# Graph network kernel: superblocks of 28 quads instead of 26, dense products a superblock ahead, and superblock sums added in four steps

### What is the reference?

```python
h = relu(layernorm(x))                       # 12500 nodes x 128
h = h @ lin_w.T + lin_b
for i in range(3):
    m = h @ weight[i]
    agg = segment_sum(m[src], dst, 12500)    # 212500 edges, sorted by dst
    h = gru_cell(agg, h, w_ih, w_hh, b_ih, b_hh)   # r, z, n gates of 128
return x + h
```

### Which lines change?

`SQ` goes from 26 to 28 with `DQ` still 12, so the 212500 edges are padded to 15 superblocks (420 quads) instead of 16 (416 quads). A superblock has 16 gathered quads, eight steps instead of seven. In layers 1 and 2 the dense products run 98 blocks (one superblock) ahead: 70 blocks at the end of the layer before, 28 ahead of the layer's first step, and the rest spread evenly over the steps instead of 14 a step. A superblock's twelve sums are added three at a time in four successive steps, and a tile's gate products wait only for the superblock sums that the tile needs. One bound on the plan's lowest node is new.

```diff
-SQ = 26
+SQ = 28
-LEAD = 5
+HEAD = 28
+LEAD = 98
+FINISH = 3
+ADD_GROUPS = 4
+    def own_blocks(layer, s, lead):
+        first = NB * DENSE0[layer]
+        count = NB * len(DENSE_OF[layer])
+        if s < DENSE_FROM[layer]:
+            return first + lead
+        steps = STEPS[layer] - DENSE_FROM[layer] - (FINISH if lead else 0)
+        return first + lead + min(-(-(count - lead) * (s + 1 - DENSE_FROM[layer]) // steps), count - lead)
+
+    def needed_quads(layer, t):
+        last = min(NQ, int(bound(t)) + 1) - 1
+        return DQ * max(DENSE0[layer] + last // SQ - DENSE_OF[layer][0] + 1, DENSE0[layer])
...
     def ready_after(layer, t):
...
-        dense = begun + GSB - 1 - (LEAD if layer else 0)
+        lead, spread = (LEAD, ADD_GROUPS - 1) if layer else (0, 0)
+        blocks = NB * (DENSE0[layer] + i + 1)
+        dense = next(s for s in range(-1, STEPS[layer]) if own_blocks(layer, s, lead) >= blocks) + spread
...
     def dense_blocks(ahead):
...
+            lead = LEAD if ahead and layer else 0
+            end = NB * (DENSE0[layer] + len(DENSE_OF[layer]))
+            if lead:
+                at[layer, -1] = range(d, d + HEAD)
+                d += HEAD
...
+                now = own_blocks(layer, s, lead)
...
+                    now = min(now, end + LEAD - HEAD)
+                at[layer, s] = range(d, max(d, now))
+                d = max(d, now)
...
     def units_and_sums(blocks_at, ahead):
...
-                    summed[d // NB] = where
+                    groups = ADD_GROUPS if ahead and where[0] else 1
+                    for g in range(groups):
+                        summed.setdefault((where[0], where[1] + g), []).append(
+                            (d // NB, range(g * DQ // groups, (g + 1) * DQ // groups)))
...
     (gate_products)
-                if dense_done(summed, layer, s):
-                    pe.wait_ge(s_dadd, dense_done(summed, layer, s))
+                quads = dense_done(summed, layer, s) if general else needed_quads(layer, t)
+                if quads:
+                    pe.wait_ge(s_dadd, quads)
...
-            def add_superblock(layer, kg, s):
+            def add_superblock(layer, kg, quads, s):
                 k = DENSE_OF[0][kg] if kg < KD else (kg - KD) % NSB
-                dve.wait_ge(s_dense, UN * SLICES * (kg + 1))
+                if quads[0] == 0:
+                    dve.wait_ge(s_dense, UN * SLICES * (kg + 1))
+                if layer:
+                    dve.wait_ge(s_zero, NT * layer)
                 dve.wait_ge(s_add, added(layer, s + 1))
-                for half in range(2):
-                    count = DQ // 2
-                    values = lows_of(SQ * k + half * count, count)
...
+                for part in (quads[:len(quads) // 2], quads[len(quads) // 2:]) if len(quads) > 6 else (quads,):
+                    values = lows_of(SQ * k + part[0], len(part))
...
     (VectorE, end of a step)
+                    for kg, quads in summed.get((layer, s), ()):
+                        add_superblock(layer, kg, quads, s)
```

More of the change, by code:

```diff
@@ L110, in gated_graph_layers @@
     STEP_BLOCKS = 2 * HB
-    assert NB == GSB * STEP_BLOCKS and UBUF * HB == STEP_BLOCKS
+    assert UBUF * HB == STEP_BLOCKS
     def bound(t):
         return NQ / NODES * TN * (t + 1) + MARGIN
+    def own_blocks(layer, s, lead):
[8 more added lines that the diff above has]
+        return DQ * max(DENSE0[layer] + last // SQ - DENSE_OF[layer][0] + 1, DENSE0[layer])
     def ready_after(layer, t):
@@ L149, in dense_blocks @@
         at, d = {}, 0
-        ends = [NB * (DENSE0[layer] + len(DENSE_OF[layer])) for layer in range(LAYERS)]
         for layer in range(LAYERS):
-            for s in all_steps(layer, TILES_AT[layer]):
[L153 to L167, removed]
+            lead = LEAD if ahead and layer else 0
[3 more added lines that the diff above has]
+                d += HEAD
+                assert d == NB * DENSE0[layer] + lead
+            step_of = {t: step for step, t in TILES_AT[layer].items()}
+            for s in all_steps(layer, TILES_AT[layer]):
+                now = own_blocks(layer, s, lead)
+                if ahead and layer < LAYERS - 1 and now == end and s >= STEPS[layer] - FINISH:
+                    parts = 0
+                    while parts < PARTS - 2 and s >= step_of[2 * HB * P * (parts + 2) // TN - 1] + TAIL_SPARE:
+                        parts += 1
+                    now = min(max(d, end) + STEP_BLOCKS, max(d, end + parts * 2 * HB))
+                    now = min(now, end + LEAD - HEAD)
+                at[layer, s] = range(d, max(d, now))
+                d = max(d, now)
+        assert d == NB * (DENSE0[-1] + NSB)
         return at
@@ L188, in gated_graph_layers @@
     AHEAD, BEHIND = dense_blocks(True), dense_blocks(False)
[L189 to L193, removed]
     def added(layer, s):
@@ L198, in dense_done @@
     def dense_done(summed, layer, s):
-        return DQ * sum(1 for where in summed.values() if where < (layer, s))
+        return sum(len(quads) for where, adds in summed.items() for _, quads in adds if where < (layer, s))
+    for layer in range(LAYERS):
+        for s, t in TILES_AT[layer].items():
+            assert needed_quads(layer, t) <= dense_done(units_and_sums(AHEAD, True)[1], layer, s)
     with ExitStack() as ctx:
@@ L698, in layer_steps @@
             def layer_steps(layer, tiles_at, units):
+                for w in units.get((layer, -1), ()):
+                    widen(w)
                 for s in all_steps(layer, tiles_at):
@@ L881, in layer_steps @@
                 _, summed = units_and_sums(blocks_at, wide is None)
+                for d in blocks_at.get((layer, -1), ()):
+                    dense_block(d)
                 for s in all_steps(layer, tiles_at):
@@ L971, in _ @@
             dve.wait_ge(s_dst, 4)
-            nc.vector.tensor_scalar(lowest, allext[:, 1, :], -1.0, None, ALU.mult).then_inc(s_plan, 1)
+            nc.vector.tensor_scalar(lowest, allext[:, 1, :], -1.0, float(NODES - 1), ALU.mult, ALU.min
+                                    ).then_inc(s_plan, 1)
             nc.vector.tensor_tensor(span, allext[0:1, 0, :], allext[0:1, 1, :], ALU.add).then_inc(s_plan, 1)
@@ L1144, in add_step @@
                     nc.vector.tensor_tensor(cols, cols, window(n, h), ALU.add).then_inc(s_add, 1)
-            def add_superblock(layer, kg, s):
+            def add_superblock(layer, kg, quads, s):
                 k = DENSE_OF[0][kg] if kg < KD else (kg - KD) % NSB
-                dve.wait_ge(s_dense, UN * SLICES * (kg + 1))
+                if quads[0] == 0:
+                    dve.wait_ge(s_dense, UN * SLICES * (kg + 1))
+                if layer:
+                    dve.wait_ge(s_zero, NT * layer)
                 dve.wait_ge(s_add, added(layer, s + 1))
-                for half in range(2):
-                    count = DQ // 2
-                    values = lows_of(SQ * k + half * count, count)
-                    for j in range(count):
-                        q = half * count + j
-                        cols = aggT[:, bass.ds(values[j], W)]
+                for part in (quads[:len(quads) // 2], quads[len(quads) // 2:]) if len(quads) > 6 else (quads,):
+                    values = lows_of(SQ * k + part[0], len(part))
+                    for low, q in zip(values, part):
+                        cols = aggT[:, bass.ds(low, W)]
                         if kg or q:
@@ L1260, in layer_steps @@
                 units, summed = units_and_sums(blocks_at, wide is None)
+                for w in units.get((layer, -1), ()):
+                    split(w)
+                for kg, quads in summed.get((layer, -1), ()):
+                    add_superblock(layer, kg, quads, -1)
                 for s in all_steps(layer, tiles_at):
@@ L1278, in layer_steps @@
                         gate_n(layer * NT + tiles_at[s])
-                    ended = [kg for kg, where in summed.items() if where == (layer, s)]
                     for w in units.get((layer, s), ()):
-                        while ended and UN * SLICES * (ended[0] + 1) <= w - UBUF * UN:
-                            add_superblock(layer, ended.pop(0), s)
                         split(w)
-                    for kg in ended:
-                        add_superblock(layer, kg, s)
+                    for kg, quads in summed.get((layer, s), ()):
+                        add_superblock(layer, kg, quads, s)
             with dve.If(general < 1):
```

### Where does the old version spend its time?

One profiled execution on the slowest core, in us unless ns is written; L12 is line 12 of the kernel. 1 busy time (PEld: TensorE's weight loads), 2 busy tenths in 40 slices (PEclk: granted clock), 3 DMA queues, 4 the chain that ended last, 5 costly groups with the idle time before them and its releaser, 6 DMA issues.

```text
span 5195.2 us, 76481 instructions
## 1 busy us (share of the span) xinstructions
PE 3644.5 (70%) x24940; PEld 2903.4 (56%) x24941; DVE 2730.3 (53%) x7740; ACT 2652.0 (51%) x3881; POOL 3183.0 (61%) x3230
## 2 busy tenths in 40 slices
PE   5266677777676677774777777776747777677776
PEld 3144454455444466674666666665646666566665
DVE  7244444444444455563555555555535555555554
ACT  4055555555555455563555555555535555455553
POOL 4666666666666666635666666666456666666665
PEclk8588788787878788887888888888878888888887
DMA  7366666666666776675666666666756666666664
GB/s 250 81 190 191 185 190 190 187 190 191 188 188 190 211 248 203 217 235 170 224 204 214 221 217 212 200 217 215 226 163 213 204 211 203 202 199 210 205 215 133
DMA packets 782768, 1039.47 MB, mean 200 GB/s; under 512 B 91560, under 2 KB 656936, under 8 KB 782376
## 3 DMA queue, kind: packets, MB, share of 16 engines
q1 hardware_dynamic: 515064, 645.79, 38.0%
q0 software_dynamic: 152064, 311.63, 22.0%
q10 hardware_dynamic: 115248, 77.10, 4.7%
HBM read 783.68 MB, written 250.48 MB: 199 GB/s over the span
## 4 chain that ended last, share of the span: by engine, by line
PE 46%; issue 17%; DVE 14%; another core or an unknown queue 14%; ACT 5%; DVEq 2%; DMA 1%; POOL 1%; ACTq 0%; SPq 0%; POOLq 0%
PE psum L841 20%; PE psum L823 14%; PE psum L796 4%; DVE message_halves L1257 4%; PE psum L808 4%; DVE message_halves L1255 4%; ACT wide_counts L666 2%; DVEq L1110 2%; DVE aggT L1158 1%; ACT messages_region L689 1%; PE psum L766 1%; PE psum L768 1%; PE psum L767 1%; PE psum L779 1%
## 5 line engine op out<-in xcount | busy, mean ns | idle before, releaser
L549 POOL DMA_INDIRECT ring_region<-messages,edge_src x3168 | 3129.0, 988 | 1916.5 <-issue 1137.8
L666 ACT CAST wide_counts<-messages_region 128x864 fp32r<-128x864 f16 (+1 forms) x1596 | 1550.5, 1031 | 937.4 <-remote 557.2
L841 PE MATMUL psum<-wide_counts,message_halves 128*128 128x432 f32 x7448 | 1771.3, 392 | 144.0 <-issue 128.4
L841 PEld LDWEIGHTS psum<-wide_counts,message_halves 128*128 128x128 f32 x7448 | 1518.0, 207 | 327.8 <-issue 221.9
L823 PE MATMUL psum<-messages_region 128*128 128x238 bf16 (+2 forms) x5376 | 899.1, 324 | 377.9 <-issue 272.7
L689 ACT CAST messages_region<-psum 128x504 f16<-128x504 f32 x1344 | 738.9, 585 | 589.7 <-remote 265.2
L823 PEld LDWEIGHTS psum<-messages_region 128*128 128x128 bf16 x5376 | 585.1, 119 | 691.5 <-issue 529.0
L1255 DVE CAST message_halves<-messages_region 128x256 fp32r<-128x256 f32 (+1 forms) x1596 | 613.2, 384 | 651.0 <-remote 464.9
L808 PE MATMUL psum<-onehot,ring_region 128*128 128x36 bf16 x9504 | 402.8, 180 | 582.0 <-issue 498.7
L1257 DVE TENSOR_TENSOR message_halves<-messages_region,message_halves 128x256 fp32r<-128x256 f32 (+1 forms) x1596 | 751.3, 471 | 55.0
L1144 DVE TENSOR_TENSOR aggT<-aggT,psum 128x36 f32 x792 | 152.4, 192 | 1065.6 <-remote 928.8
(11 more groups left out here) (103 smaller groups left out, 1591.2 us busy)
## 6 DMA issues: line engine op xcount, KB each, us to landing
messages_region<-counts SPq DMA_DIRECT2D x532, 768.0 KB
counts<-messages_region SPq DMA_DIRECT2D x1344, 128.0 KB
ring_region<-messages,edge_src POOLq DMA_INDIRECT x3168
messages<-pieces_out ACTq DMA_DIRECT2D x98, 192.0 KB
messages_region<-plain SPq DMA_DIRECT2D x21, 896.0 KB
temps<-states ACTq DMA_DIRECT2D x98, 128.0 KB
states<-temps ACTq DMA_DIRECT2D x98, 128.0 KB
plain<-temps ACTq DMA_DIRECT2D x98, 128.0 KB
```

The source lines that it names most:

```text
L549: nc.gpsimd.indirect_dma_start(out=rows[:, n % RING, h * QC + c, :], out_offset=None, in_=messages[layer], in_offset=bass.IndirectOffsetOn ...
L666: nc.scalar.copy(wide_counts[:, v % UBUF, :, cols], stage[v % ABUF][:, :, cols]).then_inc(s_wide, 1)
L841: mm = nc.tensor.matmul(psum[:, 6 + kg % 2, 0:DQ * W], halves[:, v % UBUF, b % HB, half * P:(half + 1) * P], wide_counts[:, v % UBUF, :, c ...
```

### How fast was the old version?

| | |
|---|---|
| time, median of 3 | 5216.63 us (5189.3 to 5225.96) |
| the profiled execution | 5196.9 us, span 5195.2 us |
| TensorE matmul busy | 3644.5 us, 70% |
| GpSimd busy | 3183.0 us, 61% |
| VectorE, ScalarE busy | 53%, 51% |
| granted TensorE clock, mean | 0.813 |
| chain that ended last | TensorE 46%, issue 17%, VectorE 14%, unknown queue 14% |

### What did the forecast say?

TensorE's instruction queue was taken as the limit: savings of 135, about 75 and perhaps 150 us, less 60 for added steps and 90 for lost overlap, give about 210 us less: 5005 us, range 4860 to 5200.

### Did it help?

Change in run time: +5.8%.

| | before | after |
|---|---|---|
| time, median of 10 runs each | 5214.08 us | 5506.52 us |
| ratio, 95% interval | | 1.0579 (1.0556 to 1.0601) |
| profiled execution's span | 5195.2 us | 5506.2 us |
| granted TensorE clock, mean | 0.813 | 0.780 |
| gathered steps | 396 | 420 |

What follows compares the result with a forecast made beforehand.

Steps and rivals of the forecast that it cites:

- That GpSimd has slack, that its extra idle time is a full ring, and that TensorE's queue is the limit: Gathered steps: eight gathers need about 10.0 us of 12.3 to 12.6 us a step; TensorE's instruction queue sets the pace.
- a floor of 10.0 us a step: GpSimd's gathers: eight of 0.95 us, each following 0.30 us later, need about 10.0 us a step when nothing holds them.
- 588 dense matmuls fewer, 135 us: TensorE's dense products: 7448 to 6860 matmuls, at about 0.23 us each, give 135 us.
- 336 counting matmuls fewer, 75 us: TensorE's counting products: 5376 to 5040 matmuls, at 0.17 to 0.3 us with their stalls, give about 75 us.
- the 10.9 us forecast: Steps of the later layers: roughly 10.9 us each after the change, with 11.8 us in the counting stage.
- Waits for sums: 150 of 237 us to be given back: Gate products on TensorE: 38 waits behind chains of twelve sums cost 236.6 us; perhaps 150 of 237 come back.
- 24 steps added at 2.5 us each, 60 us: Added gathered steps: 24 products each on TensorE, with stalls about 2.5 us a step, cost 60 us.
- The way to the other side: Gathers set the pace: 24 steps add 300 us, waits return 100, near 5400 us; slower by over 1% 0.15.

### Why was the prediction wrong?

The forecast was 5005 us, faster, and the kernel took 5507 us. **The main cause: a gather costs about 1.5 us of the kernel's time almost regardless of TensorE's work, and the change adds 192 of them (3168 to 3360, 24 steps of eight).** The gathered stages went on at 12.1 to 12.6 us a step, nearly as before (12.3 to 12.6), and together lasted 258 us longer. With one gather of eight left out of each step the changed kernel took 4906 us, 1.43 us less for each; with the old superblocks of 26 quads and all else of the change in place it took 5237 us, within half a per cent of the kernel before.

- **That GpSimd has slack, that its extra idle time is a full ring, and that TensorE's queue is the limit: this step failed.** (The ring is the buffer of gathered rows, four steps deep; a step's gathers wait for the signal that the sums of four steps earlier are done.) It took the 2 us or so that GpSimd waits between two steps' gathers as time that shorter TensorE work would give back, down to a floor of 10.0 us a step. With half of the dense matmuls left out of the changed kernel, TensorE lost 3430 matmuls and the time fell by 49 us only (5458 us), with 270 gathers in 400 us against 268 and no stage under 11.9 us a step. The wait was real, but it was not caused by the amount of TensorE's work: mostly the sums were done, and their signal came late (below).
- **588 dense matmuls fewer, 135 us, and 336 counting matmuls fewer, 75 us.** The counts were right and little of the gain came: the counting stage kept 12.6 us a step although each step held fewer rounds, and the steps of the later layers went from 12.3 to 12.1 us, not to the 10.9 us forecast. TensorE's idle time took up what its work gave.
- **Waits for sums: 150 of 237 us to be given back.** The waits did fall, from 236.6 to 102.7 us, by 134 us, and the time did not follow. With the new order and the old shape they fell to 88.7 us, and the kernel was 25 us slower than before. The later sums also cost something: in layers 1 and 2 four tiles instead of one wait beyond the layer's last step, and GpSimd's pause between these layers rose from 53.2 to 85.4 us.
- **24 steps added at 2.5 us each, 60 us: this term was mis-sized.** I priced a gathered step by its products on TensorE. It costs its eight gathers and the pause behind them, about 11 us: 270 us between the old and the new shape under the new schedule, for 24 steps.
- **The way to the other side was the mechanism.** I had said that 24 steps at 12.4 us add 300 us, less 100 us from the waits, near 5400 us, and gave slower by over 1% only 0.15. The 300 us were close; the 100 us never came.

What should have been read from the trace of before: 255 gathers in 400 us while counting and 261 in layer 2. TensorE's work in these two stages is quite different (2291 matmuls, none of them dense, against 1864, nearly half of them dense), and the gathers' pace was the same. A resource that keeps one pace through two stages with different work beside it is the likelier limit.

The DMA engines' share was no limit: it fell from 0.69 to 0.63 in the counting stretch while the gathers' pace held. Nor was the 0.95 us of the gather's row its price: the next row follows 0.30 us later, and leaving a gather out was worth 1.43 us. The Trainium skill ("Perfetto Trace Analysis", section "DMA Instruction — SWDGE (GPSIMD)") says that the profile ends such a row when its descriptors are made, not when data have moved. This trace agrees: with the gather queue's packets taken in order of their start, 48 to a gather, a gather's last packet ends 1.9 us after its row (median).

Why is the pace 1.5 us and not the 1.25 us at which gathers follow one another inside a step? Eight gathers take 10.0 us, and a pause of 2.1 to 2.7 us (mean of a stage) follows. In the counting stage of the kernel after, the sums that free a slot, then the last gather before a pause and the one behind it:

```profile
1119.98 0.76 PE L830 MATMUL psum<-onehot,ring_region 128*128 128x36 bf16 x24
```

```profile
1124.50 0.94 POOL L568 DMA_INDIRECT ring_region<-messages,edge_src  x1 [0.30 <-issue]
1127.74 1.04 POOL L568 DMA_INDIRECT ring_region<-messages,edge_src  x1 [2.30 <-remote]
```

The sums end at 1120.74 and the burst of gathers at 1125.44, but the trace has TensorE's signal only at 1126.96, and GpSimd goes on 0.78 us later. So it is with most pauses. Of the 304 pauses of 1 to 20 us between two steps' gathers (919 us), in 250 (680 us) the last of these sums had ended, by its row, before the last gather did, by a median of 4.3 us, and the signal came a median of 1.5 us after that gather's end. In the kernel before these were 237 of 309 pauses (618 of 900 us). The ends of matmuls are modelled in the profile; but with one gather a step the signal came 0.01 us after the end put down in the same way (median), and GpSimd did wait for TensorE. So the pause comes mostly with the gathers as well, and was there to be seen in the trace of before. What stays open is by what path gathers hold the signal back; whether a deeper ring would shorten the pause was not tried.

### To carry to other kernels

Find which unit of work keeps a constant rate through stages that differ in everything else, and price a reshaping by that unit: here gathers at about 1.5 us, so superblocks of 28 quads with 16 gathered, in place of 26 with 14, were a loss: even with half of the dense matmuls left out the kernel took 5458 us, for 5214 before. The wait of a producer for a ring slot is no proof that the consumer is short of time: look whether the consumer's work had ended before the signal came, and take work from the consumer in a trial before counting on the slack. And time that a wait on a busy-looking engine gives back counts only if that engine is the one that bounds.

### What was not expected of the hardware?

**While GpSimd runs gathers one behind another, TensorE at times starts only one instruction every 0.7 us or a multiple of it, and the profile shows nothing that it waits for.** TensorE in a stretch of layer 2 of the kernel after (start, us busy, engine, line, operation, idle before):

```profile
4604.82 0.52 PE L863 MATMUL psum<-wide_counts,message_halves 128*128 128x432 f32 x1 [1.43 <-issue]
4606.25 0.52 PE L863 MATMUL psum<-wide_counts,message_halves 128*128 128x432 f32 x1 [0.91 <-issue]
4606.96 0.52 PE L863 MATMUL psum<-wide_counts,message_halves 128*128 128x432 f32 x1 [0.19 <-issue]
4608.36 0.20 PE L830 MATMUL psum<-onehot,ring_region 128*128 128x36 bf16 x1 [0.88 <-issue]
4609.75 0.19 PE L830 MATMUL psum<-onehot,ring_region 128*128 128x36 bf16 x1 [1.18 <-issue]
4611.15 0.21 PE L830 MATMUL psum<-onehot,ring_region 128*128 128x36 bf16 x1 [1.22 <-issue]
4612.55 0.19 PE L830 MATMUL psum<-onehot,ring_region 128*128 128x36 bf16 x1 [1.19 <-issue]
4614.65 0.19 PE L830 MATMUL psum<-onehot,ring_region 128*128 128x36 bf16 x1 [1.91 <-issue]
4615.38 0.19 PE L830 MATMUL psum<-onehot,ring_region 128*128 128x36 bf16 x1 [0.54 <-issue]
4617.45 0.71 PE L830 MATMUL psum<-onehot,ring_region 128*128 128x36 bf16 x18 [1.88 <-issue]
```

GpSimd and ScalarE in the same stretch:

```profile
4611.89 0.95 POOL L568 DMA_INDIRECT ring_region<-messages,edge_src  x1 [0.30 <-issue]
4613.14 0.94 POOL L568 DMA_INDIRECT ring_region<-messages,edge_src  x1 [0.30 <-issue]
4618.95 1.01 POOL L568 DMA_INDIRECT ring_region<-messages,edge_src  x1 [4.87 <-PE psum L830]
```

```profile
4615.36 0.47 ACT L630 ACTIVATE temps<-psum,small 128x256 f32<-128x256 f32 x1 [22.03 <-remote]
```

The last gather of the burst ends at 4614.08; at 4617.45 the rest of the 24 gathered products run in 0.71 us. ScalarE's sigmoid starts at 4615.36, although the gate products that it waits for had run by 4596.8; the trace has their signal at 4615.34. So this signal, too, came late. GpSimd's gather at 4618.95, in contrast, waits for sums that really were late: the stalled products end at 4618.16. TensorE's idle time put down to issue (no releaser in the profile), before dense, counting and gathered products together, was 900 us in the kernel before, 1005 us with the old shape under the new order, 1195 us after, 1313 us with half of the dense matmuls, 728 us with seven gathers a step, and under 25 us with one gather a step. It comes and goes with the gathers, though not in proportion to them, and grew when TensorE had less to do.

A rival for these stalls would be the fetching of TensorE's instructions: the Trainium skill ("Advanced Engine Details and Errata", section ISA Cache) gives cache lines of 16 KB, 256 instructions each. The runs speak against that as the sole cause: with one gather a step the instruction queue of the profile moved the same 208 packets (3.41 MB) as in the full change, and the stalls were gone. By what path gathers hold TensorE up is not shown by any run here.

**An idler TensorE is also a slower one.** The mean granted clock (a mix of its two levels, 1.2 and 2.4 GHz, the latter being 1.0) was 0.946 with one gather a step (TensorE's matmuls busy 86%), 0.813 before (70%), 0.780 after (66%) and 0.705 with half of the dense matmuls (58%), and a dense matmul took 375, 392, 404 and 481 ns. So some of what the change took off TensorE was spent again on the rest. The clock did not set the time: it was lowest with half of the dense matmuls, and that kernel took 49 us less than the full change.
